# Negated row maxima on ScalarE, and masked scores lowered tile by tile on GpSimd, in a top-k attention kernel

**Profile.** The page is one execution under the profiler, slowest core; times in us unless marked ns, Lnnn a source line. Parts: engine busy times, 40 slices in busy tenths (PEclk is TensorE's granted clock), DMA queues, the critical chain, the costliest instruction groups (busy, mean ns, idle before and its releaser), DMA issues. The chain is left out here.

```text
span 4617.9 us, 90251 instructions
## 1 busy us (share of the span) xinstructions
PE 3832.6 (83%) x22026; PEld 2720.1 (59%) x22026; DVE 3846.5 (83%) x22176; ACT 2192.0 (47%) x7588; POOL 2581.5 (56%) x4937
## 2 busy tenths in 40 slices
PE   5888888888888888888888888888888679889688
PEld 3555565555655555556555555655565458656477
DVE  4999999999999999999999999999999332556522
ACT  2555555555555555555555555555555233322133
POOL 2767766776776666767766676667667320111210
PEclk8888778878887778878888787777878589777599
DMA  2111111111111111111111111111111100000000
GB/s 81 31 27 27 26 26 26 27 30 30 26 31 24 28 26 26 26 26 26 32 26 28 26 26 26 26 26 26 26 26 28 40 1 1 1 1 1 1 1 19
DMA packets 176316, 110.29 MB, mean 24 GB/s; under 512 B 74418, under 2 KB 172852, under 8 KB 175796
## 3 DMA queue, kind: packets, MB, share of 16 engines
q1 hardware_dynamic: 175796, 104.51, 11.5%
HBM read 16.39 MB, written 2.10 MB: 4 GB/s over the span
## 5 line engine op out<-in xcount | busy, mean ns | idle before, releaser
L739 DVE MATCH_REPLACE8 left<-top,left 128x112 f32<-128x112 f32 (+17 forms) x5408 | 1409.0, 266 | 0.0
L753 DVE MAX8 top<-left 128x8 f32<-128x112 f32 (+18 forms) x5600 | 1368.4, 283 | 3.4
L669 ACT COPY pT<-bank 128x128 f32<-128x128 f32 (+11 forms) x1536 | 346.7, 265 | 947.7 <-PE bank L597 939.7
L597 PE MATMUL bank<-spost,e 128*128 128x128 f32 (+15 forms) x2816 | 593.7, 348 | 126.0 <-POOL spost L859 125.9
L590 PE MATMUL bank<-gathered,pre 128*128 128x40 f32 (+31 forms) x2048 | 535.4, 386 | 81.5 <-DMA gathered<-dots 51.5
L857 POOL TENSOR_TENSOR rtotal<-total,minus_one 128x2 f32<-128x2 f32 x512 | 384.7, 751 | 384.4 <-ACT e_early L660 189.5
L597 PEld LDWEIGHTS bank<-spost,e 128*128 128x128 f32 (+15 forms) x2816 | 396.8, 197 | 322.3 <-POOL spost L859 165.0
L842 POOL TENSOR_SCALAR below<-mixed,top 128x136 f32<-128x136 f32 (+8 forms) x576 | 566.2, 995 | 0.0
L590 PEld LDWEIGHTS bank<-gathered,pre 128*128 128x128 f32 x2048 | 376.1, 225 | 190.6 <-issue 94.3
L859 POOL TENSOR_SCALAR spost<-post,rtotal 128x128 f32<-128x128 f32 x1024 | 392.6, 394 | 124.1 <-PE bank L597 77.8
L739 DVE MATCH_VALUE_LOAD left<-top,left 128x8 f32 x5408 | 401.0, 74 | 5.0
(11 more groups left out here) (208 smaller groups left out, 7305.9 us busy)
## 6 DMA issues: line engine op xcount, KB each, us to landing
gathered<-dots SPq DMA_DIRECT2D x32, 144.0 KB
gathered<-dots SPq DMA_DIRECT2D x32, 140.0 KB
gathered<-dots SPq DMA_DIRECT2D x32, 136.0 KB
gathered<-dots SPq DMA_DIRECT2D x32, 132.0 KB
v<-in_mem_v SPq DMA_DIRECT2D x32, 128.0 KB, 2.3
gathered<-dots SPq DMA_DIRECT2D x32, 128.0 KB
ew<-in_ew SPq DMA_DIRECT2D x16, 256.0 KB, 5.5
gathered<-dots SPq DMA_DIRECT2D x32, 124.0 KB
```

The costliest lines, as they stand in the source:

```text
L597: last = nc.tensor.matmul(post_bank[n % 2][base(k):base(k) + m, k * P:(k + 1) * P], powers(n)[:, j:j + m], spost[:, n % 2, :], start=True, ...
L669: last = act.copy(pT[half][k][rows, :, at:at + ROWS], post_bank[n % 2][rows, k * P:(k + 1) * P].rearrange("p (h i) -> p h i", i=ROWS))
L739: at[n] = link(dve.match_replace(to, top[:, n % TOPS, r - 8:r], remaining(n, r - 8), TAKEN))
L753: found = dve.max(top[:, n % TOPS, r:r + 8], remaining(n, r))
```

**Starting point.**

| | us |
|---|---|
| time before, median of three runs | 4603.15 (4594.7 to 4610.32) |
| the profiled execution's own time | 4619.63 |
| its span | 4617.9 |
| VectorE (DVE) busy in the span | 3846.5 (83%) |
| TensorE (PE) busy | 3832.6 (83%) |
| GpSimd (POOL) busy | 2581.5 (56%) |
| ScalarE (ACT) busy | 2192.0 (47%) |
| from 90 to 3590 us, DVE busy | 3396.04 of 3500 |
| from 90 to 3590 us, POOL busy | 2411.80 |
| from 90 to 3590 us, ACT busy | 1879.03 |

**Reference program.**

```python
dots = jnp.where(causal[None, None], neg, dots)
vk = jax.lax.top_k(dots, TOPK)[0][..., -1:]      # TOPK = 64
dots = jnp.where(dots < vk, neg, dots)
attn = jax.nn.softmax(dots, axis=-1)
...
```

**Patch.** The negation of a pair's maxima moves from VectorE to ScalarE, which does it before the pair's first exponential and then waits for its own result. VectorE counts the first MAX8 of each high tile on another semaphore, and waits for the negation before a buffer of maxima is written again, eight tiles later. GpSimd computes the mask of a tile and adds it, then does the other tile; before, it computed both masks and then added both.

```diff
--- before.py
+++ after.py
@@ -44,6 +44,13 @@
 def cut(t):
 
     return width(t) - TOPK if t < LOW else TOPK - 1
+
+
+def pairs_negated(n):
+
+    done = highs(n + 2) // 2
+    t = n % TILES
+    return done + 1 if t == TILES - 4 else done - 1 if t == TILES - 2 else done
 
 
 def lows(n):
@@ -645,11 +652,18 @@
                 else:
                     act.copy(scores(n), mix_bank[k % 2][:, 0:w]).then_inc(s_x, 1)
 
+            def act_negate(act, n):
+
+                act.wait_ge(s_max, highs(n + 2))
+                act.mul(nmax[:, n % TILES:n % TILES + 2], top[:, n % TOPS:n % TOPS + 2, 0], -1.0).then_inc(s_nmax, 1)
+                act.wait_ge(s_nmax, pairs_negated(n))
+
             def act_exp(act, n):
+                if n % 2 == 0 and not is_low(n):
+                    act_negate(act, n)
                 if is_cut(n):
                     act.wait_ge(s_cut, cuts(n + 1))
                 if not is_low(n):
-                    act.wait_ge(s_nmax, highs(n + 2) // 2 if n % 2 == 0 else highs(n + 1) // 2)
                     if is_cut(n):
                         act.activation(powers(n), scores(n), ACT.Exp, bias=column(nmax, n),
                                        accum_out=column(total, n)).then_inc(s_e, 1)
@@ -723,6 +737,8 @@
                     wait(dve, s_thr, cuts(n - 1))
                     if n >= TOPS and is_cut(n - TOPS):
                         dve.wait_ge(s_cut, cuts(n - TOPS + 1))
+                    if n >= TOPS and not is_low(n - TOPS):
+                        dve.wait_ge(s_nmax, pairs_negated((n - TOPS) // 2 * 2))
                     if not is_low(n):
                         one, two = scores(n)[:, 0:w[n] // 2], scores(n)[:, w[n] // 2:w[n]]
                         at[n] = link(dve.tensor_tensor(larger[n], one, two, ALU.max))
@@ -730,16 +746,18 @@
                 for n in picky:
                     if not is_low(n):
                         dve.wait_ge(s_dve, at[n])
-                    at[n] = link(dve.max(top[:, n % TOPS, 0:8], remaining(n, 0)))
+                        dve.max(top[:, n % TOPS, 0:8], remaining(n, 0)).then_inc(s_max, 1)
+                    else:
+                        at[n] = link(dve.max(top[:, n % TOPS, 0:8], remaining(n, 0)))
                 for r in range(8, TOPK, 8):
                     going = [n for n in picky if r <= cut(n % TILES)]
                     for n in going:
-                        dve.wait_ge(s_dve, at[n])
+                        if r == 8 and not is_low(n):
+                            dve.wait_ge(s_max, highs(n + 1))
+                        else:
+                            dve.wait_ge(s_dve, at[n])
                         to = rest[n] if is_low(n) else remaining(n, r - 8)
                         at[n] = link(dve.match_replace(to, top[:, n % TOPS, r - 8:r], remaining(n, r - 8), TAKEN))
-                    if r == 8 and picky and not is_low(both[0]):
-                        a = both[0] % TOPS
-                        dve.tensor_scalar(nmax[:, t:t + 2], top[:, a:a + 2, 0], -1.0, None, ALU.mult).then_inc(s_nmax, 1)
                     if r == TOPK // 2:
                         for n in again:
                             dve.wait_ge(s_dve, both_at[n])
@@ -1005,7 +1023,6 @@
                                     pool_spost(pool, n)
                             for n in done_now:
                                 pool_below(pool, n)
-                            for n in done_now:
                                 pool_cut(pool, n)
                             pool_finish(pool, s, t)
                             pool_prepare(pool, s, t)
```

**Outcome.** Change in run time: +1.2%.

| | us |
|---|---|
| predicted | 4578 (4562 to 4602) |
| after, median of six runs | 4642.64 (4638.07 to 4656.94) |
| before, median of six runs | 4590.86 (4569.2 to 4610.32) |
| ratio after to before | 1.0116, 95% interval 1.0083 to 1.0149 |
| span of the profiled execution, after (before) | 4655.2 (4617.9) |

The account below looks back on a forecast made before the run. VectorE, busy 3396.04 of the top-k stage's 3500 us, was taken to set the pace. From 4603 us, 30 of removal came off and 5 for an extra wait went on: 4578 us, range 4562 to 4602.

Parts of the forecast that it names:

- The failed step: On ScalarE, 47% busy: room for the 352 new operations; reading maxima a pair later, except a step's last, the detour delays no exponential.
- VectorE is the limit: In the top-k stage VectorE, busy 3396.04 of 3500 us, sets the pace; shortening its queue there shortens the kernel.
- the removal: On VectorE's top-k queue: taking off 352 negations saves about 30 us, from 25 for slots and another 8 in stalls.
- The allowance of 5 us for the extra wait of VectorE: Before first operations of about 18 tiles in each of 32 steps: the wait never holds; 5 us for issuing it.
- GpSimd's order does no harm: On GpSimd, 56% busy: room for the changed order, the same work, and the first tile handed on sooner.
- the strongest way to the other side: VectorE's TENSOR_TENSORs meeting GpSimd's: if 100 more at 0.56 us, 4634 us; slower by over 0.3% had chance 0.10.

**Why the prediction was wrong.**

**The main cause of the loss is the negation on ScalarE, with the wait for its own result.** With GpSimd's order alone changed and the negation still on VectorE the kernel took 4593.74 us; the changed kernel, which adds only the move to ScalarE, took 4642.64, 49 us more. Under GpSimd's order as before the same addition cost more. With the negation on both engines that kernel took 4679.14 us beside 4599.47 for the kernel before, which is 80 us more. With it on ScalarE alone it took 4704.67 us, and without any negation 4590.42, a difference of 114 us between two series whose kernels before took 4597.06 and 4599.47. The 352 operations with their waits hold ScalarE's queue for about 0.24 us each, from the negation's start to the exponential's, 84 us in all. So 49 us, and 80 to 114 under the other order, came from something that holds a half-idle engine for 84.

**The failed step was that ScalarE, 47% busy, had room, so that no exponential would be late.** The 352 new operations were put at nothing and cost the 49 us above. The step argued from a mean over the span and from when the maxima are found. The input was indeed there in time (in the changed kernel ScalarE stood 0.0 us ahead of its negations), but the negations lengthened a queue that others wait for: VectorE's wait for the exponentials of a step's last pair rose from 19.8 us to 87.4. ScalarE's exponential gives the sum whose reciprocal GpSimd takes, GpSimd scales the projection with it, TensorE multiplies, and ScalarE copies the probabilities out before it goes on to the next pairs in its fixed order. Much of ScalarE's idle time lies inside this ring, where it waits for the others. These are its largest wait before, and GpSimd's two waits for exponentials, before and then with the negation on ScalarE and the old order on GpSimd:

```profile
ACT pT L669 <- PE bank L597: 939.7, 639, 6.2
```

```profile
POOL rtotal L857 <- ACT e_early L660: 189.5, 96, 6.5
...
POOL rtotal L857 <- ACT e L654: 170.9, 207, 2.1
```

```profile
POOL rtotal L875 <- ACT e_early L674: 233.4, 96, 6.4
POOL rtotal L875 <- ACT e L668: 229.6, 238, 2.2
```

GpSimd's waits rose from 360.4 to 463.0 us in these two rows. Under GpSimd's new order they rose less, from 315.7 us with the negation on VectorE to 366.3 in the changed kernel, in profiles with granted clocks of 0.818 and 0.798. VectorE meets the ring at a few places: the output projection of the stream (TensorE) and the last pair's exponential. Between the kernel without a negation and the one with it on ScalarE, the old order on GpSimd in both, these two waits grew from 61.9 to 125.3 us and from 31.2 to 88.7, 121 us together beside the 114 of the medians. When the last exponential was issued earlier in the changed kernel, its wait fell by 33 us, a wait for GpSimd's masks grew by 19 and VectorE's masking operation by 17, and the time stayed at 4646.81 us. That fits a ring that is late as a whole; no run shows it link by link.

The Trainium skill, "Perfetto Trace Analysis", section "Optimizing Scalar/DVE Operations", says that when VectorE is saturated, moving work to ScalarE may make sense. Here VectorE was busy 97% of the attention stretch, and the kernel with the move was 1.2% slower: the measurement decides. The section "Optimization Strategy" of the same page, which looks at the gaps of the limiting engine and follows the semaphores that end them, fits what the runs show; VectorE's gaps named ScalarE and TensorE.

**VectorE is the limit: right for the removal, and too simple.** The removal was put at 30 us: 25 for 352 slots of 0.07 us, and 8 for stalls. The parts do not quite meet (25 and 8 are 33, and 352 times the 30 ns named is 10.6, not 8). The 352 slots measured 32.1 us from start to next start, so the term was well sized on VectorE's timeline. Without any negation the ratio to before was 0.9958, about 19 us with an interval of 3 to 36, and the two medians are 9 us apart. With the negation on both engines the kernel took 4679.14 us, with it on ScalarE alone 4704.67, each in its own series. This second pair suggests no gain at all from the slots once ScalarE is late, though the intervals of their ratios overlap (1.0096 to 1.0234 and 1.014 to 1.0261).

**The allowance of 5 us for the extra wait of VectorE:** no run took it away alone. The kernels with it show no wait of VectorE for ScalarE's negation. Ahead of the first operations of its tiles, which stand behind this wait, VectorE stood 13.6 us in all with the negation on both engines and 16.6 with it on ScalarE alone, beside 12.2 before. In the changed kernel it was 53.7, of which 39.9 ended with GpSimd's adding of the causal mask, and in the kernel with GpSimd's order alone changed 31.9.

**GpSimd's order does no harm: right, and the strongest way to the other side was wrong.** That way was collisions of VectorE with GpSimd's additions, made more frequent by the new order, and 4634 us. The time came near that, 4642.64, by another way; that is luck. With the order alone changed the kernel took 4593.74 us beside 4597.06 (ratio 0.997 to 1.003), and VectorE's TENSOR_TENSORs were busy less, not more (602.0 us beside 623.3). The order even gave back part of the loss: with the negation on ScalarE the ratio was 1.0201 under the old order and 1.0116 under the new. A part of this is in the traces: VectorE's masking of a step's last pair took 53.8 us (875 ns each) with the negation on ScalarE under the old order, and 30.5 us (514 ns) under the new; with the negation on VectorE it was 58.1 and 33.6. Its wait for the output projection was 125.3 and 46.6 us, which the clock may have changed too (below). That handing the first tile on sooner does this is argued only.

**Still open.** Whether the negation's own 0.21 us or the waits written around it matter more was not tried. Nor is it settled what the granted clock adds. The runs of the kernel with the negation on ScalarE and the old order had 0.775 to 0.788, those of the kernel before beside them 0.798 to 0.811, and within a kernel the runs with less clock were the slower ones (before: 4613.62 us at 0.798, 4574.38 at 0.811). The clock may carry part of that kernel's loss or follow from it. VectorE's wait for the output projection goes with the clock more than with the negation: over eight profiled executions it was 125.3 us at 0.776, 92.0 at 0.784, 46.6 to 73.4 at 0.797 to 0.799, 33.1 at 0.806 and 34.2 at 0.818. So its rise to 125.3 is not shown to be the ring's. The wait for the last exponential does not go with the clock: at 0.798 it was 19.8 us before and 87.4 after. And the mean clock alone does not set the time: with the negation on both engines one execution took 4681.65 us at 0.741 and another 4676.63 at 0.786. The clock does not explain the changed kernel's loss: at 0.807 that took 4638.07 to 4643.86 us, and the kernel before 4587.2. It may hold a part of the 49 us beside the kernel with GpSimd's order alone changed, whose runs had 0.803 to 0.818: that took 4607.75 us at 0.803 and 4611.74 at 0.804, and the changed kernel 4651.12 at 0.801 and 4641.41 at 0.806, so some 30 to 43 us stand at nearly the same clock.

**What to carry to other kernels.**

An engine that is half idle has room only where its idle time is not spent in a ring with the engines that it feeds. Before moving work to it, follow one item's path through the fixed orders and ask what stands behind the new operation in its queue; here 84 us on a 47% busy engine cost 49 us in one order of GpSimd's work and 80 or more in the other. Test each half of a change alone, and the two together: the new order on GpSimd was worth nothing by itself and about 60 us once ScalarE had the negation. A saving on the busiest engine is worth its slots only while nothing else has begun to end its waits.

**What the runs showed of the hardware.**

An operation of two columns (128x2) was free on neither engine, and dearer on ScalarE as it was written. On VectorE it had a mean duration of 182 ns and held the queue for about 91 ns (32.1 us over 352, stalls included; 70 ns undisturbed); on ScalarE it had 207 ns and, with the wait for its own result, held the queue for about 240. How much of the 240 that wait is was not measured.

In the profile of the changed kernel part of VectorE's rows are longer without being further apart:

```profile
2515.66 0.15 DVE L760 MATCH_VALUE_LOAD left<-top,left 128x8 f32 x1
2515.73 0.36 DVE L760 MATCH_REPLACE8 left<-top,left 128x144 f32<-128x144 f32 x1
2515.93 0.36 DVE L771 MAX8 top<-left 128x8 f32<-128x140 f32 x1
...
2519.98 0.08 DVE L760 MATCH_VALUE_LOAD left<-top,left 128x8 f32 x1
2520.05 0.29 DVE L760 MATCH_REPLACE8 left<-top,left 128x144 f32<-128x144 f32 x1
2520.26 0.51 DVE L771 MAX8 top<-left 128x8 f32<-128x140 f32 x2
```

The starts are 0.07 and 0.20 or 0.21 us apart in both stretches, while the durations of the first two rows differ by 0.07. The mean of MATCH_VALUE_LOAD was 94 ns in this profile, 74 in that of the kernel before, and 75 in that with the negation on ScalarE and GpSimd's order as before. Here durations of overlapping operations were no measure of the queue; distances between starts were.
